# Output pieces spread evenly over the expert slots and moved between the weight copy and the low half of x

**Trace summary.** How to read it: one execution, slowest core, us unless ns; L and a number is a source line. 1 busy time by engine, 2 the same in 40 slices (tenths; PEclk the granted TensorE clock), 3 DMA queues, 4 the chain that set the end, 5 groups by cost and what they waited for, 6 DMA issues and landing times. The chain is left out here.

```text
span 1000.4 us, 25610 instructions
## 1 busy us (share of the span) xinstructions
PE 870.7 (87%) x7463; PEld 711.9 (71%) x7463; DVE 805.0 (80%) x2271; ACT 720.2 (72%) x1759; POOL 614.2 (61%) x813
## 2 busy tenths in 40 slices
PE   2469999999999999999999998983299999999990
PEld 1347777777776776776777775652199999999990
DVE  2558898899999999999998987867356678887795
ACT  4666888888888887888888565563167688778673
POOL 9100354445676676676867776577346688778774
PEclk9577999999999999999999999995599999999995
DMA  2034454354464454454344454406323444555533
GB/s 58 28 99 125 102 147 107 106 127 97 113 148 106 116 140 111 122 148 111 99 139 119 120 137 132 119 24 152 92 72 100 120 136 134 158 161 146 144 108 95
DMA packets 137336, 115.51 MB, mean 115 GB/s; under 512 B 17633, under 2 KB 125797, under 8 KB 137201
## 3 DMA queue, kind: packets, MB, share of 16 engines
q1 hardware_dynamic: 127984, 96.42, 37.2%
q0 software_dynamic: 8640, 16.93, 5.3%
q10 hardware_dynamic: 576, 0.53, 0.2%
HBM read 61.12 MB, written 52.58 MB: 114 GB/s over the span
## 5 line engine op out<-in xcount | busy, mean ns | idle before, releaser
L603 POOL TENSOR_SCALAR_AFFINE_SELECT b_PT<-b_PT 128x256 f32<-128x256 f32 (+1 forms) x384 | 194.2, 521 | 181.6 <-ACT b_PT L800 178.0
L1123 DVE TENSOR_REDUCE b_m_neg<-b_ps_m 128x2 f32<-128x512 f32 (+1 forms) x384 | 256.5, 681 | 41.0 <-PE b_ps_m L1550 22.3
L800 ACT ACTIVATE b_PT<-b_ps_s 128x512 f32<-128x512 f32 x384 | 223.9, 598 | 55.7 <-PE b_ps_s L1526 27.6
L1956 POOL DMA_INDIRECT results<-e_Y,e_X x142 | 166.2, 1170 | 79.0 <-DVE e_Y L2044 47.0
L643 POOL DMA_INDIRECT slots<-c_pay,b_pos x128 | 131.0, 1023 | 43.6 <-issue 31.0
L2005 ACT ACTIVATE e_h<-e_ps,e_bb 128x256 f32<-128x256 f32 x284 | 112.2, 474 | 56.6 <-PE e_ps L2139 56.3
L2147 PE MATMUL e_ps_y<-c_w,e_h 128*128 x1136 | 140.2, 277 | 0.0
L2147 PEld LDWEIGHTS e_ps_y<-c_w,e_h 128*128 128x128 f32 x1136 | 134.2, 194 | 0.1
L1550 PE MATMUL b_ps_m<-c_QK 128*128 128x256 f32 x512 | 120.8, 325 | 0.0
L1529 PE MATMUL b_ps_s<-c_QK 128*128 128x512 f32 x256 | 117.2, 468 | 1.0 <-ACT b_PT L800 0.9
L1543 PE MATMUL b_ps_m<-c_QK 128*128 128x128 f32 x512 | 97.2, 314 | 0.0
(11 more groups left out here) (230 smaller groups left out, 2125.6 us busy)
## 6 DMA issues: line engine op xcount, KB each, us to landing
c_QK<-qk_scr SPq DMA_DIRECT2D x128, 192.0 KB
qk_scr<-b_qk_hi SPq DMA_DIRECT2D x64, 256.0 KB, 2.7
e_X<-slots SPq DMA_DIRECT2D x71, 130.0 KB, 2.2
qk_scr<-b_qk_lo SPq DMA_DIRECT2D x32, 256.0 KB, 2.9
f_G<-results SPq DMA_DIRECT2D x32, 256.0 KB, 3.3
a_X<-in_L_attn_x_dram SPq DMA_DIRECT2D x16, 256.0 KB, 6.6
x<-a_X SPq DMA_DIRECT2D x16, 256.0 KB
b_X<-x SPq DMA_DIRECT2D x32, 128.0 KB, 5.6
```

The source lines that it names most:

```text
L603: nc.gpsimd.affine_select(out=tri, in_=tri, compare_op=ALU.is_ge, fill=0.0, base=0, pattern=[[0, tri.shape[1]], [1, P]], channel_multiplie ...
L800: nc.scalar.activation(PT[:, g % 2, q % 3], ps_s[:, q % 2], ACT.Exp, scale=HD ** -0.5).then_inc(s_e, 1)
L1123: nc.vector.tensor_reduce(out, scores, AX.X, ALU.max, negate=True).then_inc(s_red, 1)
L1956: nc.gpsimd.indirect_dma_start(dram["results"][:, :], bass.IndirectOffsetOnAxis(X[:, j % NB_X, u, D:D + 1].bitcast(u32), 0), Y[:, n, u, :] ...
```

**Old kernel.**

| what | value |
|---|---|
| median of 3 runs | 1004.47 us (1002.09 to 1006.2) |
| time of the profiled execution | 1002.16 us |
| its span in the trace | 1000.4 us |
| TensorE busy, whole span | 870.7 us (87%) |
| VectorE busy | 805.0 us (80%) |
| ScalarE busy | 720.2 us (72%) |
| GpSimd busy | 614.2 us (61%) |
| expert stage in the trace | from about 720 us to the end |

**Computes.**

```python
x = x + attn(layernorm(x))                       # gated recurrent cell, one step per row
# second layer, on y = layernorm(x):
h = layernorm_g1_b1(y + attention(y) @ w_o)      # 16 causal heads of size 8
probs = softmax(h @ wg); top 2 of 8 experts, weights w renormed
moe = sum over the 2 experts of w * (gelu(h @ w1[e] + bb1[e]) @ w2[e] + bb2[e])
out = x + layernorm_g2_b2(h + moe)
```

**Modification.** The finishing pieces are laid out anew. The last group of four tiles is cut into two parcels of two tiles (`PARCELS`). The sum comes six slots after `REACH` and not five; gain and last addition are in slots of their own; a parcel is loaded at `REACH + NB_X`, or when its buffer has been stored. A parcel whose sum would fall into the last two slots or behind is put behind them, and the parcels there are spaced so that one ends before the next begins. The additions of b2 to x1 (`residual`) run in slots 5 to 20, one a slot, with their loads one a slot. VectorE makes its pieces of slot s between the copy of the weights for s + 1 and the low half for s + 1, where it made them at the end of the slot; from slot 70 on they stay at the end. ScalarE signals once per parcel.

```diff
 NQB = len(BATCHES)
 NB_G = 6
 SEGS = NQB * E
-REACH = [2 * (LAST[BATCH_OF[2 * g + 1]] + 1) + E - 1 for g in range(NTILE // 4)]
+PARCELS = [(t, 4) for t in range(0, NTILE - 4, 4)] + [(NTILE - 4, 2), (NTILE - 2, 2)]
+REACH = [2 * (LAST[BATCH_OF[(t + n - 1) // 2]] + 1) + E - 1 for t, n in PARCELS]
 def combine_slots():
     at = []
-    for g in range(GROUPS):
-        soonest = REACH[g] + 5
+    for g in range(len(PARCELS)):
+        soonest = REACH[g] + 6
         if at:
-            soonest = max(soonest, at[-1] + (3 if at[-1] < SLOTS else 8))
+            soonest = max(soonest, at[-1] + 3)
         at.append(soonest)
+    for g in range(len(PARCELS)):
+        if at[g] >= SLOTS - 2:
+            at[g] = SLOTS
+            if at[g - 1] >= SLOTS:
+                at[g] = at[g - 1] + (5 if PARCELS[g][1] == 4 else 10)
     return at
 SUM_AT = combine_slots()
-LOAD_AT = [max(REACH[g] + NB_X, SUM_AT[g] + 4) for g in range(GROUPS)]
 STATS_AT = [c + 1 for c in SUM_AT]
 MEANS_AT = [c + 2 for c in SUM_AT]
 ROOT_AT = [c + 2 for c in SUM_AT]
 SHIFT_AT = [c + 4 for c in SUM_AT]
 NORM_AT = [c + 5 for c in SUM_AT]
-GAIN_AT = [c + 7 for c in SUM_AT]
-XB_AT = [min(c - 1, SLOTS - 3 + g - 14) for g, c in enumerate(SUM_AT)]
-LAST_AT = [c + 7 for c in SUM_AT]
-STORE_AT = [c + 14 for c in SUM_AT]
+GAIN_AT = [c + 8 for c in SUM_AT]
+LAST_AT = [c + 9 for c in SUM_AT]
+STORE_AT = [c + 16 for c in SUM_AT]
+LOAD_AT = [max(REACH[g] + NB_X, STORE_AT[g - NB_G] + 1 if g >= NB_G else 0) for g in range(len(PARCELS))]
 END = max(STORE_AT) + 1
...
             def residual(g):
-                wait(sync, s_x1[g % 2], 16 * (g // 2))
-                sync.dma_start(kept["x1"][:, 4 * g:4 * g + 4, :], x1_t[:, 4 * g:4 * g + 4, :]).then_inc(s_x1[g % 2], 16)
+                wait(sync, s_x1[g % 4], 16 * (g // 4))
+                sync.dma_start(kept["x1"][:, 4 * g:4 * g + 4, :], x1_t[:, 4 * g:4 * g + 4, :]).then_inc(s_x1[g % 4], 16)
             def results(g):
-                n = g % NB_G
+                n, (t, w) = g % NB_G, PARCELS[g]
                 last = REACH[g] - 1
                 for j in range(last - NB_E + 1, last + 1):
                     sync.wait_ge(s_out[j % NB_E], 32 * (j // NB_E) + 32)
                 wait(sync, s_store[n], 16 * (g // NB_G))
                 for k in range(TOPK):
-                    sync.dma_start(G[:, n, k], r_t[:, k, 4 * g:4 * g + 4, :]).then_inc(s_res[n], 16)
+                    sync.dma_start(G[:, n, k, 0:w], r_t[:, k, t:t + w, :]).then_inc(s_res[n], 16)
             def store(g):
-                n = g % NB_G
+                n, (t, w) = g % NB_G, PARCELS[g]
                 sync.wait_ge(s_last, g + 1)
-                sync.dma_start(out_t[:, 4 * g:4 * g + 4, :], G[:, n, 1]).then_inc(s_store[n], 16)
+                sync.dma_start(out_t[:, t:t + w, :], G[:, n, 1, 0:w]).then_inc(s_store[n], 16)
             for s in range(END + 8):
                 if s < SLOTS:
                     rows(s)
-                if s >= NB_X and s % 4 == 0 and (s - NB_X) // 4 < GROUPS:
-                    residual((s - NB_X) // 4)
-                for g in range(GROUPS):
+                if NB_X <= s < NB_X + GROUPS:
+                    residual(s - NB_X)
+                for g in range(len(PARCELS)):
                     if STORE_AT[g] == s:
                         store(g)
                     if LOAD_AT[g] == s:
                         results(g)
             for k in range(NB_G):
-                sync.wait_ge(s_store[k], 16 * len(range(k, GROUPS, NB_G)))
+                sync.wait_ge(s_store[k], 16 * len(range(k, len(PARCELS), NB_G)))
...
             def root(g):
-                m = g % 2
+                m, w = g % 2, PARCELS[g][1]
                 pool.wait_ge(s_mv, g + 1)
-                wait(pool, s_norm, 4 * (g - 1))
-                nc.gpsimd.tensor_scalar(var[:, m], mv[:, m, :, 1], LN_EPS, None, ALU.add).then_inc(s_var, 1)
+                wait(pool, s_norm, g - 1)
+                nc.gpsimd.tensor_scalar(var[:, m, 0:w], mv[:, m, 0:w, 1], LN_EPS, None, ALU.add).then_inc(s_var, 1)
                 pool.wait_ge(s_var, g + 1)
-                nc.gpsimd.tensor_tensor(rstd[:, m], var[:, m], power[:, :], ALU.pow).then_inc(s_rstd, 1)
+                nc.gpsimd.tensor_tensor(rstd[:, m, 0:w], var[:, m, 0:w], power[:, 0:w], ALU.pow).then_inc(s_rstd, 1)
             for s in range(END):
-                for g in range(GROUPS):
+                for g in range(len(PARCELS)):
                     if ROOT_AT[g] == s:
                         root(g)
                 if s < SLOTS:
...
                 for t in ts:
-                    nc.scalar.activation(G[:, n, 1, t, :], G[:, n, 0, t, :], ACT.Identity, bias=shift[:, m, t:t + 1],
-                                         scale=rstd[:, m, t:t + 1]).then_inc(s_norm, 1)
+                    last = nc.scalar.activation(G[:, n, 1, t, :], G[:, n, 0, t, :], ACT.Identity, bias=shift[:, m, t:t + 1],
+                                                scale=rstd[:, m, t:t + 1])
+                if ts[-1] == PARCELS[g][1] - 1:
+                    last.then_inc(s_norm, 1)
             for s in range(END):
                 n = s % 2
...
             def residual(g):
                 row = kept["x1"][:, 4 * g:4 * g + 4, :]
-                dve.wait_ge(s_x1[g % 2], 16 * (g // 2) + 16)
+                dve.wait_ge(s_x1[g % 4], 16 * (g // 4) + 16)
                 nc.vector.tensor_tensor(row, row, kept["b_b"][:, :, :].to_broadcast([P, 4, D]), ALU.add).then_inc(s_xb, 1)
...
             def last(g):
-                n = g % NB_G
+                n, (t, w) = g % NB_G, PARCELS[g]
                 dve.wait_ge(s_gain, g + 1)
-                dve.wait_ge(s_xb, g + 1)
-                nc.vector.tensor_tensor(G[:, n, 1], G[:, n, 0], kept["x1"][:, 4 * g:4 * g + 4, :], ALU.add).then_inc(s_last, 1)
-
-            for s in range(END):
-                if s == 0:
-                    weights(s)
-                    low(s)
-                if s < SLOTS:
-                    biased(s)
-                if s + 1 < SLOTS:
-                    weights(s + 1)
-                    low(s + 1)
-                if 1 <= s <= SLOTS:
-                    weighted(s - 1)
-                for g in range(GROUPS):
-                    if XB_AT[g] == s:
-                        residual(g)
+                dve.wait_ge(s_xb, t // 4 + 1)
+                nc.vector.tensor_tensor(G[:, n, 1, 0:w], G[:, n, 0, 0:w], kept["x1"][:, t:t + w, :], ALU.add).then_inc(s_last, 1)
+
+            def pieces(s):
+                if 5 <= s < 5 + GROUPS:
+                    residual(s - 5)
+                for g in range(len(PARCELS)):
                     if SUM_AT[g] == s:
                         sums(g)
                     if STATS_AT[g] == s:
...
                         gain(g)
                     if LAST_AT[g] == s:
                         last(g)
+
+            for s in range(END):
+                if s == 0:
+                    weights(s)
+                    low(s)
+                if s < SLOTS:
+                    biased(s)
+                if s + 1 < SLOTS:
+                    weights(s + 1)
+                    pieces(s)
+                    low(s + 1)
+                if 1 <= s <= SLOTS:
+                    weighted(s - 1)
+                if s + 1 >= SLOTS:
+                    pieces(s)
```

More of the change, by code:

```diff
@@ L1875, in run_experts @@
         s_out = [sem(f"e_out{k}") for k in range(NB_E)]
-        s_x1 = [sem(f"e_x1{k}") for k in range(2)]
+        s_x1 = [sem(f"e_x1{k}") for k in range(4)]
         s_xb = sem("e_xb")
@@ L2008, in _ @@
                     gated(s)
-                for g in range(GROUPS):
+                for g in range(len(PARCELS)):
                     if NORM_AT[g] == s:
                         norm(g, (0, 1))
-                    if NORM_AT[g] + 1 == s:
+                    if NORM_AT[g] + 1 == s and PARCELS[g][1] == 4:
                         norm(g, (2, 3))
@@ L2047, in sums @@
             def sums(g):
-                n = g % NB_G
+                n, w = g % NB_G, PARCELS[g][1]
                 dve.wait_ge(s_res[n], 32 * (g // NB_G) + 32)
-                nc.vector.tensor_tensor(G[:, n, 0], G[:, n, 0], G[:, n, 1], ALU.add).then_inc(s_sum, 1)
+                nc.vector.tensor_tensor(G[:, n, 0, 0:w], G[:, n, 0, 0:w], G[:, n, 1, 0:w], ALU.add).then_inc(s_sum, 1)
             def stats(g):
-                m, n = g % 2, g % NB_G
+                m, n, w = g % 2, g % NB_G, PARCELS[g][1]
                 dve.wait_ge(s_sum, g + 1)
                 wait(dve, s_mv, g - 1)
-                for t in range(4):
+                for t in range(w):
                     last = nc.vector.bn_stats(st[:, m, t, :], G[:, n, 0, t, :])
@@ L2068, in shifts @@
             def shifts(g):
-                m = g % 2
+                m, w = g % 2, PARCELS[g][1]
                 dve.wait_ge(s_rstd, g + 1)
-                wait(dve, s_norm, 4 * (g - 1))
```

(32 more changed lines are left out.)

**Forecast.** TensorE was taken to set the pace until about 977 us; 1004.5 - 7.5 - 0.4 + 3.4 - 0.3 = 999.7 us, put at 999.2 us for small losses before 880 us, range 995 to 1004.

**Outcome.** Change in run time: -0.71%.

The kernel after takes 995.87 us (median of 5 runs, 995.2 to 997.95) against 1003.15 us for the kernel before on the same chip (5 runs, 1001.07 to 1006.2). The ratio is 0.9929, with a 95% interval of 0.9909 to 0.995: faster by 0.7%. The profiled spans are 994.1 and 1000.4 us.

The account below looks back on a forecast made before the run.

Parts of the forecast that it names:

- 8.4 us won up to the last weighted result: Slots: TensorE's end 7.5 us earlier, last weighted result 0.4 us earlier still, plus small losses in stretches before 880 us.
- stretches ahead of 880 us: Slots before 880 us: they have small losses too, which took the forecast from 999.7 to 999.2 us.
- 3.4 given back at the end: Behind the last weighted result: last addition ends about 22.5 us after it, not 19.1, giving back 3.4 us.
- a smaller last store: Very end of the kernel: the smaller last store returns 0.3 us.
- TensorE sets the pace: Where the change acts: TensorE sets the pace until about 977 us, 3.41 us a slot undisturbed.
- late loads and crowded slots delay it: Slots: TensorE waits 5.2 us for the low half, VectorE 13.0 us for loads; the change removes most.
- The 7.5 us that it put on the slots: Slots: TensorE's end was expected some 7.5 us earlier.
- the 7.2 us of missing products: Two later stretches: TensorE starts 63 products too few, 2.1 slots or 7.2 us, some of it the clock at 0.96.
- the forecast said three: Slots: loads are issued up to three slots earlier.
- the pieces ahead of the low half fill time in which VectorE waits for ScalarE: VectorE's slots: pieces placed ahead of the low half use its wait for ScalarE; no separate size given.
- A half parcel: Behind the last slot: two half parcels follow each other, each taking an estimated 4.9 us.
- The feared late loads of x1: Slots: x1 loads land late, holding up low halves 0.6 us in 16 slots; end at 1010 us; chance of slower 0.12.

**Why the prediction was right, and where its steps missed.**

The main cause of the measured 0.7% is that the results of the experts, which a later sum on VectorE adds up, are loaded back in time. In the kernel before a load stood in SyncE's queue four steps behind the step of its own sum, and so behind row loads that wait for later scatters. VectorE waited 13.0 us for loads, up to 4.03 us at once. Behind these waits stood the low half of x, which TensorE's first product of the next slot needs, and TensorE waited for it (5.2 us in all). With the early loads alone, put into the kernel before, VectorE's wait fell to 0.4 us, the first products of slots 0 and 70 came from 252.0 to 245.6 us apart (243.8 with the whole change), and the kernel took 995.56 us beside 995.87 with the whole change (ratios to before 0.9938 and 0.9929). With late loads put back into the kernel after, it took 1018.36 us.

The forecast was 5.3 us less than before; the medians differ by 7.3 us and the profiled spans by 6.30. It had 8.4 us won up to the last weighted result (7.9, and 0.5 for stretches ahead of 880 us), 3.4 given back at the end and 0.3 from a smaller last store; the trace has 8.72, 4.22 and 0.51. So the terms together came out at 5.0 us, close to the forecast, in part by luck: the end was dearer, and the slots and the store won more.

That TensorE sets the pace and that late loads and crowded slots delay it was right. The 7.5 us that it put on the slots were more than the 7.2 us of missing products that it counted behind 880 us, though it said that most of these would go. The slots won 8.2 us, as some ahead of 880 us were late too: slots 31, 37 and 39 by 1.4 us together. The loads whose sums lie in slots moved by up to four steps, where the forecast said three. Not all of the loss was waiting. From 950 to 957 us, when TensorE had stood for 2.52 us behind VectorE's wait of 4.03 us, the granted clock was 0.76, that is, partly the lower of its two levels, and slot 64 took 5.02 us where 3.44 is usual. With the early loads alone the same slot took 3.77 us at a clock of 1.00, so some 1.25 us are an estimate of what the lower clock cost there.

The statement that the pieces ahead of the low half fill time in which VectorE waits for ScalarE was true: with the pieces there VectorE waited 43.0 us for ScalarE's high half from 690 to 975 us, and 53.5 us with the same tables and the pieces at the end of each slot. But it earned nothing in the slots: with the pieces at the end the first products of slots 0 and 70 were 243.1 us apart, against 243.8. The wait that they fill was idle time of an engine that wasn't holding up TensorE, which with the pieces at the end waited for the low half in the first slot alone, 0.9 us. With the pieces ahead of the low half two slots even grew, by 0.1 and 0.3 us, where a shift that waits for its root stands ahead of it. Behind the last weighted result the placement saved 1.3 us in the trace (23.27 against 24.5), as GpSimd's last scatter instructions ran earlier against the slots. Alone, on the tables of before, the placement made the kernel slower, 1015.91 us, because sums then stood against late loads 26.4 us in all instead of 13.0. What the placement needs is early loads; what it is worth then, if anything, lies within the spread of the runs: 997.4 us without it, ratio 0.9954 against 0.9929, intervals overlapping.

The term that was mis-sized is the end. The prediction gave back 3.4 us there, so that the last addition would end 22.5 us after the last weighted result; it was 23.27, and 4.22 us were given back. Its parts were off in opposite ways. A half parcel, that is, one of the two halves into which the last group was cut, was put at 4.9 us and took 4.3 (983.11 to 987.46, 987.39 to 991.73 us). The group that was moved behind the last slot cost more than the 0.4 us that the forecast leaves for it (22.5 less two halves of 4.9 is 12.7, beside 12.3 before): its shift, VectorE's step behind the root, waits 2.83 us for a root that GpSimd runs only after the last four scatter instructions, and so the first half parcel starts 14.65 us behind the last weighted result, where before the whole last group started at 12.27. That is 2.4 us; the two halves, 8.6 us for 6.8, are the other 1.8. With the last group whole and the end of before put back into the kernel after, the stretch was 19.10 us and the kernel took 990.94 us, its ratio 0.9899 against 0.9929, intervals overlapping.

The other 1.3 us of the difference between the two profiled spans lie ahead of the expert stage, in unchanged code, and belong to no step: in the eight kernels profiled here, which share that code, the first product of the stage starts anywhere from 720.0 to 723.8 us. The feared late loads of x1, the rows that the last addition needs, didn't come about: after the change no wait for them is in the trace.

What stays open: how the rest of the gain in the slots, 1.8 us (245.6 to 243.8), divides between the later sums, the spread gain and last addition, and the additions of b2 in slots 5 to 20; these weren't tried apart. The 1.8 us rest on one profiled execution of each kernel; the times don't tell the early loads alone from the whole change.

**What to carry to other kernels.**

In a queue that runs in program order, a load's place in the list is its time: put it right behind the last wait that it needs, not beside the instruction that will use it. Moving a waiting instruction into another engine's idle time helps only if what it waits for is early enough there; check that first, since the same move cost 1.5% on late loads. When work is moved behind the last product to relieve the steady part, count what it queues behind there: here about half of the 8.7 us that the slots won was given back at the end.

**What the runs showed of the hardware.**

GpSimd's scatter instructions became shorter although nothing in them changed: 142 of them took 166.2 us before (1170 ns each) and 153.1 us after (1078 ns each), 163.1 us with the early loads alone, 157.4 us with the new tables and the pieces at the end of the slot, and 155.3 us (1093 ns each) with the place of the pieces in VectorE's order changed alone. So their length moves, by up to 9%, with what runs beside them; the last of these runs points to VectorE, but no run isolates which of its instructions matters.
